# A two-layer pre-activation convolution, re-tiled from 14 output rows per tile to 32 rows in two column phases with a halo operand

**Profiler page.** How to read it: one execution, slowest core, us unless ns; L and a number is a source line. 1 busy time by engine, 2 the same in 40 slices (tenths; PEclk the granted TensorE clock), 3 DMA queues, 4 the chain that set the end, 5 groups by cost and what they waited for, 6 DMA issues and landing times.

```text
span 4969.5 us, 81099 instructions
## 1 busy us (share of the span) xinstructions
PE 4639.1 (93%) x21216; PEld 2041.3 (41%) x21216; DVE 3045.4 (61%) x3718; ACT 3769.6 (76%) x3581; POOL 3100.0 (62%) x2374
## 2 busy tenths in 40 slices
PE   0689999999999999999999999999999999999999
PEld 0233444444444444444444444444444444444444
DVE  6778666676666666666666666666666665444433
ACT  0567777788777877778777787778777788888886
POOL 0356666666666666666666666666666667666666
PEclk9999999999999999999999999999999999999999
DMA  9998799988999789997899978998799986786577
GB/s 232 269 321 246 213 269 302 273 229 245 285 303 268 224 250 291 305 257 219 259 296 295 253 220 266 300 286 242 230 275 298 274 231 197 236 253 203 145 237 214
DMA packets 369578, 1268.38 MB, mean 255 GB/s; under 512 B 59752, under 2 KB 60136, under 8 KB 369512
## 3 DMA queue, kind: packets, MB, share of 16 engines
q1 hardware_dynamic: 221944, 802.27, 58.9%
q0 software_dynamic: 144128, 465.17, 27.9%
q10 hardware_dynamic: 3440, 0.27, 0.1%
HBM read 796.39 MB, written 459.54 MB: 253 GB/s over the span
## 4 chain that ended last, share of the span: by engine, by line
PE 63%; DMA 16%; issue 8%; DVE 7%; ACT 2%; SPq 2%; POOL 1%; DVEq 1%; POOLq 0%; ACTq 0%
PE conv L513 63%; DMA x_in<-y 8%; DMA x_in<-x 5%; DMA y_cache<-x 3%; DVE y_out L660 2%; ACT high L468 2%; SPq L333 1%; DVE x_moments L580 1%; DVE x_moments L579 1%; DVE y_cache L660 1%; DVE y_moments L677 1%; ACT resid L442 0%; POOL low L307 0%; DVE tmp L632 0%; SPq L344 0%
## 5 line engine op out<-in xcount | busy, mean ns | idle before, releaser
L307 POOL TENSOR_TENSOR low<-x_hat,high 128x1024 f16<-128x1024 f32 x1168 | 2420.9, 2073 | 1380.5 <-ACT high L468 1342.9
L660 DVE SCALAR_TENSOR_TENSOR y_out<-conv,w_unscale,resid 128x1024 f32<-128x1024 f32 x1008 | 1293.5, 1283 | 1392.8 <-PE conv L513 1380.5
L513 PE MATMUL conv<-high,w_high 128*128 128x512 f16 x7008 | 1715.3, 380 | 149.7 <-ACT high L468 135.2
L462 ACT ACTIVATE x_hat<-x_in,affine 128x1024 f32<-128x1024 f32 x1008 | 1249.5, 1240 | 765.5 <-DMA x_in<-y 470.5
L513 PE MATMUL conv<-low,w_high 128*128 128x512 f16 x7008 | 1708.7, 379 | 6.3 <-POOL low L307 6.1
L513 PE MATMUL conv<-high,w_low 128*128 128x512 f16 x7008 | 1712.2, 379 | 0.0
L468 ACT CAST high<-x_hat 128x1024 f16<-128x1024 f32 x1184 | 1222.1, 1032 | 0.5
L442 ACT ACTIVATE resid<-x_in,bias 128x1024 f32<-128x1024 f32 x1008 | 1142.4, 1133 | 68.0 <-DMA x_in<-x 62.7
L513 PEld LDWEIGHTS conv<-high,w_high 128*128 128x128 f16 x7008 | 661.7, 97 | 1041.1 <-issue 172.5
L513 PEld LDWEIGHTS conv<-low,w_high 128*128 128x128 f16 x7008 | 678.8, 97 | 849.7 <-POOL low L307 10.3
L513 PEld LDWEIGHTS conv<-high,w_low 128*128 128x128 f16 x7008 | 680.7, 97 | 843.8 <-issue 6.1
(11 more groups left out here) (57 smaller groups left out, 371.2 us busy)
## 6 DMA issues: line engine op xcount, KB each, us to landing
x_in<-x SPq DMA_DIRECT2D x576, 512.0 KB
out<-y_out POOLq DMA_DIRECT2D x584, 448.0 KB, 5.2
chunks<-x SPq DMA_DIRECT2D x448, 512.0 KB, 6.5
x_in<-y SPq DMA_DIRECT2D x408, 512.0 KB
y<-y_out POOLq DMA_DIRECT2D x416, 448.0 KB, 6.2
y_cache<-x SPq DMA_DIRECT2D x64, 512.0 KB, 16.1
y_cache<-y_cache SPq DMA_DIRECT2D x184, 32.0 KB
y_cache<-y_cache POOLq DMA_DIRECT2D x168, 32.0 KB, 5.0
```

The costliest lines, as they stand in the source:

```text
L307: eng.tensor_tensor(low[:, slot, 1:W + 1], x_hat[:, slot % 2, :], high[:, slot, 1:W + 1], ALU.subtract).then_inc(low_ready, 1)
L462: nc.scalar.activation(x_hat[:, k.slot % 2, :], src, ACT.Identity, scale=affine[l][:, a:a + 1], bias=affine[l][:, a + 1:a + 2]).then_inc(x ...
L513: last = pe.matmul(conv[:, ps, half, :], w[0:kk, l, kw, :], v[0:kk, k.slot, half * BANK + kw:half * BANK + kw + BANK], start=(part == 0 an ...
L660: nc.vector.scalar_tensor_tensor(dst, conv[:, k.slot % 2, :, :].rearrange("p h n -> p (h n)"), w_unscale[:, l:l + 1], resid[:, k.slot, :], ...
```

**Timings so far.**

| | before |
|---|---|
| median of 3 runs | 4964.42 us (4960.62 to 4964.79) |
| profiled execution | 4971.2 us, span 4969.5 us |
| TensorE matmul busy | 4639.1 us, 93% |
| ScalarE, GpSimd, VectorE busy | 3769.6, 3100.0, 3045.4 us |
| first wait of TensorE, for the moments of image 0 | 153.3 us |
| `x_hat` (ScalarE), 128x1024 | 1240 ns each |
| evacuation (VectorE), 128x1024 | 1283 ns each |
| moments (VectorE), 128x512 | about 680 ns each |
| chain that ended last | PE 63%, DMA 16%, issue 8%, DVE 7% |

**Reference program.**

```python
def _gn(v, G=4, eps=1e-5):
    B_, C_, H_, W_ = v.shape
    g = v.reshape(B_, G, C_ // G, H_, W_)
    m = jnp.mean(g, axis=(2, 3, 4), keepdims=True)
    s = jnp.var(g, axis=(2, 3, 4), keepdims=True)
    return ((g - m) / jnp.sqrt(s + eps)).reshape(v.shape)
# _L0_conv_ref, _L1_conv_ref: 3x3, stride 1, pad 1, 8 -> 8 channels, + bias
x = x + _L0_conv_ref(_gn(x), L0_conv_weight, L0_conv_bias)
x = x + _L1_conv_ref(_gn(x), L1_conv_weight, L1_conv_bias)
```

**Modification.** Tiles become 32 rows: 2 column phases (even and odd columns) x 8 channels x 8 rows on the 128 partitions, and 4 groups of 8 rows x 512 columns of one phase in the free dimension. 32 tiles make an image, 512 in all, plus 14 "ghost" tiles that are only normalised and split, because a neighbour's halo needs them. Each of the two output phases has weights of 64 columns, written to its own half of the PSUM partitions, two taps ("shifted" or not) each. The rows above and below each group of 8 come from a separate operand, `halo`, which ScalarE's queue copies within SBUF from `high`, `high` and `low`; its last 32 partitions are ones, which carry the bias. A tile has 48 main and 16 halo matmuls of 512 columns. `resid` goes: the evacuation adds into the input tile in place. Eight of 32 tiles of an image stay in SBUF. Inputs, intermediate and output lie in DRAM in tile order, so a tile's load or store is one contiguous block of 1 MB. The loops are unrolled.

```diff
-ROWS_IN = P // C
-ROWS_OUT = ROWS_IN - 2
-TAPS = 3
+ROWS = 8
+QUARTERS = 4
+TILE_ROWS = ROWS * QUARTERS
+PHASES = 2
 BANK = 512
-RING = 4
-LAST_K = 32
+TILE = QUARTERS * BANK
+UNIT = 2 * BANK
+PHASE_P = P // PHASES
+HALO_P = 32
...
+LAG = 4
+RESIDENT = 8
+X_RING = 6
+CHUNK_RING = 2
+OPERANDS = 4
+HALOS = 3
+PSUM_RING = 3
...
+def resident_slot(tile):
+    return tile // 2 if tile % 2 == 0 and tile < 2 * RESIDENT else None
+def order_of_tiles(images, tiles):
+    cut = tiles - LAG
+    order = []
+    for b in range(images):
+        order += [(0, b, t, False) for t in range(tiles)]
+        if LAG and b:
+            order.append((1, b - 1, cut - 1, True))
+            order += [(1, b - 1, t, False) for t in range(cut, tiles)]
+        if LAG and b < images - 1:
+            order += [(1, b, t, False) for t in range(cut)]
+            order.append((1, b, cut, True))
+        else:
+            order += [(1, b, t, False) for t in range(tiles)]
+    return order
...
+        x_in = sb("x_in", [P, X_RING, TILE], F32)
+        stay = sb("stay", [P, RESIDENT, TILE], F32)
+        chunks = sb("chunks", [P, CHUNK_RING, TILE], F32)
+        x_hat = sb("x_hat", [P, 2, TILE], F32)
+        high = sb("high", [P, OPERANDS * QUARTERS, BANK + 2], F16)
+        low = sb("low", [P, OPERANDS * QUARTERS, BANK + 2], F16)
+        halo = sb("halo", [P, HALOS, QUARTERS, BANK + 2], F16)
...
+        def halo_pieces(k):
+            q = k.n % OPERANDS * QUARTERS
+            end = OPERANDS * QUARTERS
+            if k.tile == 0:
+                yield True, 1, q, QUARTERS - 1
+            elif q:
+                yield True, 0, q - 1, QUARTERS
             else:
+                yield True, 0, end - 1, 1
+                yield True, 1, q, QUARTERS - 1
+            if k.tile == LAST:
+                yield False, 0, q + 1, QUARTERS - 1
+            elif q + QUARTERS < end:
+                yield False, 0, q + 1, QUARTERS
+            else:
+                yield False, 0, q + 1, QUARTERS - 1
+                yield False, QUARTERS - 1, 0, 1
...
+            def copy_halo(k):
+                h = k.unit // 2 % HALOS
+                act.wait_ge(low_ready, k.n + (2 if k.tile < LAST else 1))
+                act.wait_ge(high_ready, k.n + (2 if k.tile < LAST else 1))
+                if k.unit >= 2 * HALOS:
+                    act.wait_ge(conv_done, k.unit - 2 * HALOS + 2)
+                for above, first, q, n in halo_pieces(k):
+                    row = ROWS - 1 if above else 0
+                    to = 0 if above else HALO_P // 2
+                    for part, operand in enumerate((high, high, low)):
+                        p = part * HALO_P + to
+                        act.dma_start(halo[p:p + HALO_P // 2, h, first:first + n, :],
+                                      operand[row:P:ROWS, q:q + n, :]
+                                      ).then_inc(halo_loaded[h], 16)
+            copied = 0
+            for k in tasks:
                 l = k.layer
+                if opens(k):
+                    while copied < k.n:
+                        if not tasks[copied].ghost:
+                            copy_halo(tasks[copied])
+                        copied += 1
                     act.wait_ge(params_ready[l], k.image + 1)
+                if k.resident:
+                    act.wait_ge(stay_loaded[k.place], 16 * (k.image + 1))
+                else:
+                    act.wait_ge(loaded[k.place], 16 * (k.turn + 1))
+                if k.n >= 2:
+                    act.wait_ge(low_ready, k.n - 1)
+                nc.scalar.activation(x_hat[:, k.n % 2, :], tile_of(k), ACT.Identity,
+                                     scale=affine[l][:, k.image % 2, 0:1],
+                                     bias=affine[l][:, k.image % 2, 1:2]).then_inc(x_hat_ready, 1)
+                if copied < k.n - 1:
+                    if not tasks[copied].ghost:
+                        copy_halo(tasks[copied])
+                    copied += 1
+                act.wait_ge(x_hat_ready, k.n + 1)
+                q = k.n % OPERANDS * QUARTERS
+                if k.n >= OPERANDS:
+                    act.wait_ge(conv_done, tasks[k.n - OPERANDS + 1].unit)
+                    if not tasks[k.n - OPERANDS + 1].ghost:
+                        halo_wait(act, tasks[k.n - OPERANDS + 1])
+                act.copy(high[:, q:q + QUARTERS, 1:BANK + 1],
+                         x_hat[:, k.n % 2, :].rearrange("p (q n) -> p q n", q=QUARTERS)
+                         ).then_inc(high_ready, 1)
+            while copied < len(tasks):
+                copy_halo(tasks[copied])
+                copied += 1
+            def convolve(k, u):
+                l, q0 = k.layer, k.n % OPERANDS * QUARTERS
+                h, ring = k.unit // 2 % HALOS, (k.unit + u) % PSUM_RING
+                if k.unit + u >= PSUM_RING:
+                    pe.wait_ge(y_ready, k.unit + u - PSUM_RING + 1)
+                pe.wait_ge(high_ready, k.n + 1)
+                for part, (weights, operand) in enumerate(((w_high, high), (w_low, high),
+                                                           (w_high, low))):
                     if part == 2:
+                        pe.wait_ge(low_ready, k.n + 1)
+                    for shifted in range(2):
+                        for j in range(2):
+                            for ph in range(PHASES):
+                                col = 1 if not shifted else 2 * ph
+                                pe.matmul(conv[ph * PHASE_P:(ph + 1) * PHASE_P, ring, j, :],
+                                          weights[:, l, ph, shifted, :],
+                                          operand[:, q0 + 2 * u + j, col:col + BANK],
+                                          start=(part == 0 and not shifted), stop=False)
+                halo_wait(pe, k)
+                for shifted in range(2):
+                    for j in range(2):
+                        q = 2 * u + j
+                        edge = (1 if k.tile == 0 and q == 0 else
+                                2 if k.tile == LAST and q == QUARTERS - 1 else 0)
+                        for ph in range(PHASES):
+                            col = 1 if not shifted else 2 * ph
+                            end = pe.matmul(conv[ph * PHASE_P:(ph + 1) * PHASE_P, ring, j, :],
+                                            w_halo[:, edge, l, ph, shifted, :],
+                                            halo[:, h, q, col:col + BANK],
+                                            start=False, stop=bool(shifted))
+                end.then_inc(conv_done, 1)
...
+            def evacuate(k, u):
+                l, unit = k.layer, k.unit + u
+                t = moments_at.get((l, k.tile)) if k.image < B - 1 else None
+                part = tile_of(k)[:, u * UNIT:(u + 1) * UNIT]
+                dve.wait_ge(conv_done, unit + 1)
                 nc.vector.scalar_tensor_tensor(
+                    part, conv[:, unit % PSUM_RING, :, :].rearrange("p j n -> p (j n)"),
+                    w_unscale[:, l:l + 1], part, ALU.mult, ALU.add).then_inc(y_ready, 1)
+                if t is not None:
+                    buffer, signal, turn = chunk_place(k, t)
+                    if u == 0:
+                        dve.wait_ge(signal, 16 * turn)
+                    gather(buffer, t, 2 * u, 2)
                 if l == 0:
+                    dve.wait_ge(y_ready, unit + 1)
+                    for j in range(2):
+                        at = (k.tile * QUARTERS + 2 * u + j) * 6
+                        ins = nc.vector.bn_stats(y_moments[:, at:at + 6],
+                                                 part[:, j * BANK:(j + 1) * BANK])
+                    ins.then_inc(y_moments_done, 1)
...
+            def split_low(k):
+                q = k.n % OPERANDS * QUARTERS
+                pool.wait_ge(high_ready, k.n + 1)
+                pool.tensor_tensor(low[:, q:q + QUARTERS, 1:BANK + 1],
+                                   x_hat[:, k.n % 2, :].rearrange("p (q n) -> p q n", q=QUARTERS),
+                                   high[:, q:q + QUARTERS, 1:BANK + 1], ALU.subtract
+                                   ).then_inc(low_ready, 1)
             def store(k):
+                if k.ghost or (k.resident and k.layer == 0):
                     return
+                pool.wait_ge(y_ready, k.unit + 2)
+                dst = (y, out)[k.layer][k.image, k.tile, :, :]
+                signal = stay_stored[k.place] if k.resident else stored[k.place]
+                pool.dma_start(dst, tile_of(k)).then_inc(signal, 16)
+            past = 0
+            for k in tasks:
+                while past < k.n and (opens(k) or past <= k.n - 4):
+                    store(tasks[past])
+                    past += 1
+                split_low(k)
+            while past < len(tasks):
+                store(tasks[past])
+                past += 1
...
-    x = np.ascontiguousarray(inputs["x"])
+    x = np.asarray(inputs["x"])
+    B, _, H, W = x.shape
```

(249 more changed lines are left out.)

465 lines of the change are left out of this document (114 added, 351 removed).

**After the run.** The edit cost 31.7% of the run time.

The changed kernel takes 6542.67 us (median of 4 runs, 6530.37 to 6549.74) against 4964.6 us: a ratio of 1.317 (95% interval 1.314 to 1.320), 1.58 ms slower. The profiled execution took 6549.74 us.

A forecast was written before the change was run, and what follows sets the result against it. It took a serial ring of cast, `low` and halo-copy issues as the bound: 2.06 + 4.15 + 3.4 us, period 9.6 us, 5.05 ms over 526 tiles; with about 0.15 ms start and some refills, 5230 us, range 4450 to 5700.

The forecast's parts named there:

- a ring on ScalarE and GpSimd: Cast to `high`, GpSimd's `low` and halo-copy issues on ScalarE's queue run in series: 9.6 us per tile, setting the pace.
- the price of an issue: Halo copies on ScalarE's queue: about 0.45 us per issue, 7.5 issues per tile on average, 3.4 us.
- The other two legs of the ring: Per tile, twice the width makes ScalarE's cast to `high` 2.06 us and `low` 4.15 us.
- Column phases do run side by side: On TensorE, the phases' matmuls pair up in different array halves: 32 x 0.219 = 7.0 us per tile; otherwise 7 ms and more.
- the bound of TensorE: Paired matmuls on TensorE: 7.0 us per tile, 3.6 ms for 512 tiles, a gain of about 1.0 ms.
- DMA as the second bound: DMA engines: about 1.15 GB of tiles and 0.2 GB of halo copies take 5.3 ms at 255 GB/s; contiguous blocks faster.
- The strongest way to the other side: Halo issues cost 0.34 us or less: period 8.7 us or below, time 4.75 ms; faster by over 0.2% had chance 0.36.

**Why the prediction was wrong.**

The prediction was 5230 us, slower; the kernel takes 6543 us, and the range ended at 5700. It saw a ring on ScalarE and GpSimd: the cast of a tile, GpSimd's `low` and the issues of the halo copies one behind the other, 9.6 us per tile. The side was right, that mechanism was right, and one term of its sum was too small.

**The cause.** The changed kernel is slower because ScalarE issues 7.5 DMA copies per tile of 32 rows, 0.79 us each, in series with the cast to `high` (1.90 us) and with GpSimd's `low` (3.95 us). Per tile that is 1.90 + 3.95 + 7.5 x 0.79 = 11.8 us; in the trace one cast starts 12.17 us after the one before on average, gaps and the ends of the layers included. The 526 casts fill the time from 114 to 6506 us of a span of 6548 us, and what lies before and after is the pass over the first image's moments and the last tiles. With the copies left out, and all waits kept but those for the copies, the kernel took 3863.59 us, so the halo costs 2.68 ms in all. With the same bytes in nearly twice as many issues it took 8413.85 us: the added 1.87 ms answer to 1.91 ms of added issue time. With `low` taken out of the ring, by issuing the copies behind the cast, it took 5645.76 us: the series is part of the cost, not the issues alone.

**The step that failed: the price of an issue.** The prediction took 0.45 us, a value between 0.565 us (small copies on ScalarE's own queue) and 0.34 us (a contiguous load on SyncE's). A halo issue costs more than that: 0.50 us for the first of a tile, 0.61 us for an undisturbed one behind it, which is also the median, and 0.79 us as a mean over the trace. 7.5 x 0.34 us more per tile, times 526, is 1.3 ms, as much as the gap between 5230 and 6543 us. That it fits so closely is in part luck: the cast and `low` came out 0.36 us per tile shorter than forecast, and the gaps, which the sum put at nothing, made up for that. The copies on ScalarE's own queue were the nearest measurement, and it was averaged down with that of another queue and another kind of copy. Even 0.565 us was below the mean that an issue costs in the loop, and would have given about 5.7 ms.

The Trainium skill bears on the reading of these rows: "Perfetto Trace Analysis", section "DMA Instruction — HWDGE (DVE, Sync)", says that the time shown for a DMA instruction is the wait for the descriptor generator, the generation and the sequencer's part, and not the movement of data. By that rule the time in which the bytes move is no part of an issue, and the trace agrees: copies of 16, 48 and 64 KB have a median of 0.61 us each.

**What held.** The other two legs of the ring came out slightly below the doubled times that the prediction took: 1.90 for 2.06 us for the cast, 3.95 for 4.15 us for `low`. Column phases do run side by side: a pair of half-array matmuls takes 0.217 us, as one full matmul did before (0.219 us), and without the copies the kernel's 3863.59 us is the 3.6 ms of pairs that the prediction counted as the bound of TensorE, with start and ends. The Trainium skill says as much in "TensorEngine Tiling (Array Packing)", section "Tiling Modes": different tiles of the array can load weights and multiply in parallel. The trace agrees: in the run without the copies the two matmuls of a pair start 0.02 to 0.03 us apart and take 0.38 us each, and their weight loads start as close together and take 0.11 us each.

**DMA as the second bound.** The prediction feared that the DMA engines would set the pace, 5.3 ms at the mean rate of 255 GB/s, and expected contiguous blocks to go faster. They do, by an estimate from the pages: the queue of the loads moved 802.27 MB in 58.9% of the engines' time before (span 4969.5 us) and 685.81 MB in 47.9% of it without the copies (3861.8 us), so 274 and 371 GB/s while its packets ran. The changed kernel's engines were busy 60% of the time, and its bytes do not set its pace: with the same bytes and nearly twice the issues it was 1.87 ms slower.

**The strongest way to the other side,** an issue of 0.34 us or less, did not happen in any run: the mean was 0.70 to 0.79 us on either queue, and the shortest single issue of a halo copy 0.49 us.

**The clock.** The mean granted clock fell to 0.837: after 5.64 us of idle time eight matmuls on `halo` took 1.92 us, where eight took 1.03 us in a stretch without a gap, at a granted clock of 0.50, the lower of the two levels (1.2 GHz). It came back to 0.984 when the copies were left out. TensorE was idle for 2.1 ms in front of the halo matmuls in the changed kernel, and matmuls are only 3% of the chain that ended last, so this is what the ring does to TensorE, not a cause beside it.

**What stays open.** Why some issues take 0.8 us and more (up to 2.7) in place of 0.61 was not tried. In the trace of the changed kernel they go with DMA traffic: 7% of the 871 issues begun with the DMA engines under 20% busy (over the 0.6 us from the start of the issue) took over 0.65 us, and 56% of the 1851 begun with them 50% busy or more. What the issues took above 0.61 us each adds up to 0.64 ms there and to 0.59 ms with the copies cut in half, nearly twice the issues, so it did not grow with their number; that the traffic causes it is not shown. And with the copies on SyncE's queue, at 5103.53 us, the kernel is still 2.8% behind the 4963.81 us of the kernel before on the same chip; the trace puts that on the issues (25% of the chain) and on their landing (21%), but no run took these two apart.

**What to carry to other kernels.**

Count the DMA issues of a loop as work of the engine that issues them, with the price of that queue under load and not the lowest on the page, and look where they stand in its program: here 7.5 issues of 0.79 us stood between a wait for GpSimd and the cast that GpSimd waits for next, and a design that brought TensorE from 4.6 to 3.6 ms of work (measured with the copies left out) ended 1.58 ms slower. The price goes by the number of copies and hardly by their size, so fewer and larger copies should be the first lever, which no run here tried; another place in the order gave 0.90 ms and another queue 1.44 ms, and neither brought the kernel below the time before. Before a change frees the bounding engine, write down the longest cycle of waits per tile, with every leg's duration: here that ring was the next bound.

**What the runs showed of the hardware.**

- A small SBUF-to-SBUF copy (16 partitions; 16, 48 or 64 KB) takes 0.61 us to issue on ScalarE's queue and 0.59 us on SyncE's as a median; the means are 0.70 to 0.79 us on ScalarE's queue and 0.71 us on SyncE's. Copies cut in half have the same median.
- Two matmuls of 64 columns on the two halves of the array take 0.217 us as a pair, with 512 columns streamed by each.
- The issue of a copy may begin while the same engine is still busy with an earlier cast: where the copies stood behind the cast, the first issue began 0.11 us after the start of the cast, which took 1.90 us (3016.75 and 3016.64 us). The next activation started when the issues were over, after 2.00 us without work (3020.55 us).
- A halo copy took 8.40 us from its issue to its landing in a stretch with the DMA engines full (276 GB/s), where the median of that run is 4.1 us.
